# Attention and the first expert block put in one phase, with the expert tiles planned in three stages

**Trace summary.** How to read it: one execution, slowest core, us unless ns; L and a number is a source line. 1 busy time by engine, 2 the same in 40 slices (tenths; PEclk the granted TensorE clock), 3 DMA queues, 4 the chain that set the end, 5 groups by cost and what they waited for, 6 DMA issues and landing times. The chain is left out here.

```text
span 711.8 us, 12422 instructions
## 1 busy us (share of the span) xinstructions
PE 518.4 (73%) x3470; PEld 352.3 (49%) x3471; DVE 386.5 (54%) x1281; ACT 257.3 (36%) x446; POOL 284.4 (40%) x325
## 2 busy tenths in 40 slices
PE   0566799989998986129999238899967930499980
PEld 0333344445453443129999123464534820499980
DVE  1668656878688675504444363972355673144433
ACT  1212134555455473114444614210133620244432
POOL 1237872222121246723454443425311177154452
PEclk9877556999998898559999758999988965699995
DMA  6055111112422121234443400000000013122216
GB/s 170 0 171 179 62 35 35 58 45 69 99 59 61 31 101 39 62 76 134 112 120 107 133 31 0 0 1 0 1 0 0 5 53 82 41 73 67 71 51 177
DMA packets 46460, 46.49 MB, mean 65 GB/s; under 512 B 8597, under 2 KB 39888, under 8 KB 46256
## 3 DMA queue, kind: packets, MB, share of 16 engines
q1 hardware_dynamic: 37952, 32.01, 16.7%
q0 software_dynamic: 4544, 9.35, 4.0%
q10 hardware_dynamic: 3920, 4.59, 1.9%
HBM read 32.20 MB, written 15.65 MB: 67 GB/s over the span
## 5 line engine op out<-in xcount | busy, mean ns | idle before, releaser
L531 POOL DMA_INDIRECT expert_results<-moe_y,moe_targeti x78 | 74.7, 958 | 100.5 <-DVE moe_y L426 94.5
L1047 ACT ACTIVATE at_pt<-ps 128x1024 f32<-128x1024 f32 x80 | 81.5, 1024 | 85.5 <-PE ps L700 80.6
L869 DVE TENSOR_REDUCE at_mx<-ps 128x1 f32<-128x384 f32 (+1 forms) x192 | 88.5, 504 | 27.1 <-PE ps L688 26.6
L686 PE MATMUL ps<-at_hatk,at_hatq 72*128 72x512 bf16 (+3 forms) x256 | 79.8, 354 | 15.1 <-DVE at_mx L869 9.6
L1101 POOL TENSOR_SCALAR_AFFINE_SELECT at_pt<-at_pt 128x512 f32<-128x512 f32 x64 | 39.1, 637 | 128.1 <-ACT at_pt L1047 128.0
L410 DVE COPY moe_w<-moe_w 128x512 f32 x78 | 34.5, 442 | 99.8 <-PE ps L481 69.1
L481 PE MATMUL ps<-moe_xgT,moe_w 128*128 128x128 f32 x624 | 85.6, 282 | 0.0
L491 PE MATMUL ps<-moe_w,moe_hT 128*128 x624 | 83.4, 278 | 0.0
L351 POOL DMA_INDIRECT expert_rows<-r_rows,r_sloti x64 | 62.1, 970 | 45.9 <-DVE r_sloti L236 27.1
L481 PEld LDWEIGHTS ps<-moe_xgT,moe_w 128*128 128x128 f32 x624 | 78.8, 198 | 0.1
L491 PEld LDWEIGHTS ps<-moe_w,moe_hT 128*128 128x128 f32 x624 | 76.8, 194 | 0.2
(11 more groups left out here) (278 smaller groups left out, 851.3 us busy)
## 6 DMA issues: line engine op xcount, KB each, us to landing
moe_xg<-expert_rows SPq DMA_DIRECT2D x78, 64.5 KB
at_hatq<-parts SPq DMA_DIRECT2D x48, 96.0 KB
at_hatk<-parts SPq DMA_DIRECT2D x48, 96.0 KB
moe_w<-moe_w_dram SPq DMA_DIRECT2D x8, 512.0 KB, 4.6
moe_ytok<-expert_results SPq DMA_DIRECT2D x16, 256.0 KB, 4.7
parts<-at_pt ACTq DMA_DIRECT2D x8, 384.0 KB, 3.6
ssm_tables<-ssm_tables_dram SPq DMA_DIRECT2D x35, 86.0 KB
expert_results<-moe_y,moe_targeti POOLq DMA_INDIRECT x78
```

The costliest lines, as they stand in the source:

```text
L531: pool.indirect_dma_start(ys_dram[:, :], bass.IndirectOffsetOnAxis(targeti[:, u:u + 1], 0), y[:, u, :], None).then_inc(s_st[u], 16)
L686: pe.matmul(bankA(n)[:, col:col + (t + 1) * P], hatq[0:MROW, slot, h, t * P:(t + 1) * P], hatk[0:MROW, slot, h, 0:(t + 1) * P], start=True ...
L869: m = dve.tensor_reduce(mx[:, u % 2, t, h:h + 1], bankA(n)[:, col:col + (t + 1) * P], AX.X, ALU.max)
L1047: act.activation(pt[:, u % 2, k, :], chunkB(n).rearrange("p a b -> p (a b)"), ACT.Exp).then_inc(s_e, 1)
```

**Old kernel.**

| | before |
|---|---|
| median of 3 runs, us | 706.69 (704.3 to 707.68) |
| the profiled execution, us | 713.53 (span 711.8) |
| busy, PE / DVE / ACT / POOL, us | 518.4 / 386.5 / 257.3 / 284.4 |
| mean granted clock of PE | 0.829 |
| indirect writes of token rows, both routers | 64, 62.1 us busy on POOL, 970 ns each |
| indirect writes of tile results, both expert layers | 78, 74.7 us busy on POOL, 958 ns each |

**Computes.**

```python
x = x + attn_a(layernorm(x))      # 4 x 512 tokens, 16 heads of 8, causal softmax, output projection
x = x + ffn(layernorm(x))         # 8 experts of 512, the 2 best of each token, silu, gates that sum to 1
x = x + attn_b(layernorm(x))      # spectral mixing with sin/cos tables, its own gates and a GELU MLP
x = x + ffn(layernorm(x))         # the same experts again

# ffn
probs = softmax(x @ Wr.T);  vals, idx = top_k(probs, 2);  w = vals / vals.sum(-1)
out = sum over the 2 chosen experts e of  w_e * (silu(x @ W1[e].T) @ W2[e])
```

**Modification.**

- The expert layer becomes a class whose steps can be issued tile by tile; the first expert layer is issued inside the attention phase, behind the last unit, without a barrier between them. Its buffers lie in memory of attention that is no longer needed.
- The plan is made three times: after two groups (tiles 0 to 8, full tiles alone), after three (tiles 9 to 16), after four (tiles 17 to 38).
- The router of groups 0 and 1 moves into earlier units of attention (the third batch's and the fourth's), with its 16 row writes; groups 2 and 3 are routed behind attention, their steps interleaved with expert tiles on every engine.
- The gates and the set-up of the turn tables (DVE and ACT) move from behind the last tile to behind tile 19.
- The angles of the turn tables, made by POOL ahead of unit 0, are cut into five parts behind units 0 to 4.
- Straight code covers tiles 0 to 23, loops tiles 24 to 35. Transposed rows have one PSUM bank, not two. The router of the last expert layer makes the three plans too, between its own steps.

```diff
+def full_tiles(groups):
+    return max(0, -(-(2 * groups * GT * P - NE * (P - 1)) // P))
+STAGE_GROUPS = (NG - 2, NG - 1, NG)
+FIRST = (0, full_tiles(NG - 2), full_tiles(NG - 1), NSLOT)
...
-    for i in range(8):
+UNROLLED, LOOPED = 24, 36
+    for i in range(begin, UNROLLED):
...
# Router
-    def plan(self, dve):
+    def plan(self, dve, s):
+        at, last = slice(FIRST[s], FIRST[s + 1]), s == STAGES - 1
+        dve.wait_ge(self.s_total, s + 1)
...
+        if s:
+            ch.did(dve.tensor_tensor(change[:, :], tiles[:, :], taken[:, 1:NE + 1], ALU.subtract))
+            ch.link(dve.tensor_tensor(tiles[:, :], tiles[:, :], taken[:, 0:NE], ALU.subtract))
...
+        if not last:
+            ch.link(dve.tensor_scalar(reached[:, 1:NE + 1], self.tiles_upto[:, :], float(n), None, ALU.min))
+            ch.link(dve.tensor_tensor(change[:, :], reached[:, 1:NE + 1], reached[:, 0:NE], ALU.subtract))
+            ch.link(dve.tensor_tensor(taken[:, 0:NE], taken[:, 0:NE], change[:, :], ALU.add))
...
+    def rows_written(self, sp, s, pads=NE):
+        if s == STAGES - 1:
+            sp.wait_ge(self.s_pad, 16 * pads)
+        sp.wait_ge(self.s_scat, 16 * 2 * GT * STAGE_GROUPS[s])
+        sp.wait_ge(self.s_off, 2 * (s + 1))
...
# attention: where the router's steps stand in the units
+        unit = lambda g, k, q: (GROUPS * (q + 1) + g, k)
+        for q in early_groups:
+            ROUTE_DVE |= {unit(2, 2, q): [("moments", q)], unit(2, 4, q): [("normalize", q)],
+                          unit(3, 3, q): [("first_choice", q)], unit(3, 4, q): [("second_choice", q)],
+                          unit(4, 2, q): [("slots", q)]}
+            ROUTE_PE |= {unit(3, 1, q): [("transposes", q)], unit(3, 2, q): [("logits", q)], unit(4, 1, q): [("ranks", q)]}
+        v = UNITS - GROUPS
+        ROUTE_PE[v, 3] = [("totals", 0)]
+        ROUTE_DVE[v, 4] = [("plan", 0)]
...
# PE behind the units
+            expert(0)
             for t in range(TPB):
                 pv(UNITS - 1, t)
-            route("ranks", 2)
-            for r in range(6):
-                tail(B - 1, r)
-            for what in ("transposes", "logits", "ranks"):
-                route(what, B - 1)
-            router.totals(pe)
+            router.transposes(pe, 2)
+            expert(1)
+            tail(B - 1, 0)
+            tail(B - 1, 1)
+            router.logits(pe, 2)
+            expert(2)
+            tail(B - 1, 2)
+            tail(B - 1, 3)
+            expert(3)
+            tail(B - 1, 4)
+            expert(4)
+            router.ranks(pe, 2)
+            tail(B - 1, 5)
+            expert(5)
+            router.totals(pe, 1)
+            expert(6)
+            pe.wait_ge(router.s_off, 4)
+            router.transposes(pe, 3)
+            expert(7)
+            router.logits(pe, 3)
+            expert(8)
+            expert(9)
+            router.ranks(pe, 3)
+            expert(10)
+            router.totals(pe, 2)
+            over_slot_tiles(pe, lambda i, u: experts.tensor(pe, i, u), begin=11)
...
# DVE behind the units: the same order, then
+            router.plan(dve, 2)
+            for i in range(11, 20):
+                expert(i)
+            router.gates(dve)
+            turns.vector_setup(dve)
+            over_slot_tiles(dve, lambda i, u: experts.vector(dve, i, u), begin=20)
+            experts.add_second(dve)
...
# ACT behind the units
+            for i in range(9, 20):
+                expert(i)
             router.gap_exponentials(act)
+            turns.scalar_setup(act)
+            over_slot_tiles(act, lambda i, u: experts.scalar(act, i, u), begin=20)
...
# POOL
-            turns.angles(pool, angle_temp, bias_temp)
...
+                if u < turns.PARTS:
+                    turns.angles(pool, u, angle_temp, bias_temp)
+                if u in SCATTERS:
+                    router.scatter(pool, *SCATTERS[u])
+            expert(4)
+            router.scatter(pool, 2, 0, range(0, 2))
+            expert(5)
+            router.scatter(pool, 2, 0, range(2, 4))
...
+            for i in range(8, 12):
+                expert(i)
+            router.scatter(pool, 3, 0, range(0, 2))
+            expert(12)
...
+            over_slot_tiles(pool, lambda i, u: experts.results(pool, i, u), NSLOT + 4, begin=15)
...
# the router behind the third layer (DVE)
             router.choose(dve, 2)
+            router.plan(dve, 0)
             router.slots(dve, 2)
             router.choose(dve, 3)
+            router.plan(dve, 1)
             router.slots(dve, 3)
-            router.plan(dve)
+            router.plan(dve, 2)
+            router.gates(dve)
```

More of the change, by code:

```diff
@@ L44, with __init__, take, make @@
 ROW = D + 1
+class Carver:
+    def __init__(self, whole):
+        self.whole, self.at = whole, 0
+    def take(self, n):
+        self.at += n
+        return self.whole[:, self.at - n:self.at]
+    def make(self, shape, dt=F32):
+        a = self.take(math.prod(shape[1:])).bitcast(dt)
+        if len(shape) == 3:
+            return a.rearrange("p (a b) -> p a b", a=shape[1])
+        if len(shape) == 4:
+            return a.rearrange("p (a b c) -> p a b c", a=shape[1], b=shape[2])
+        return a
 class Chain:
@@ L95, in later, with over_slot_tiles @@
     return not isinstance(tile, int) or tile >= n
-def over_slot_tiles(engine, step, steps=NSLOT + 3):
-    for i in range(8):
+UNROLLED, LOOPED = 24, 36
+def over_slot_tiles(engine, step, steps=NSLOT + 3, begin=0):
+    for i in range(begin, UNROLLED):
         step(i, i % 4)
-    with engine.Fori(8, 36, 4) as i:
+    with engine.Fori(UNROLLED, LOOPED, 4) as i:
         for u in range(4):
             step(i + u, u)
-    for i in range(36, steps):
+    for i in range(LOOPED, steps):
         step(i, i % 4)
@@ L140, in __init__ @@
         self.tiles_upto = sb("tiles_upto", [1, NE])
+        self.taken = sb("taken", [1, NE + 1])
+        self.reached = sb("reached", [1, NE + 1])
+        self.change = sb("change", [1, NE])
         self.pad_start = sb("pad_start", [1, NE], I32)
[L142 to L145, removed]
+        most = max(b - a for a, b in zip(FIRST, FIRST[1:]))
+        self.passed = sb("passed", [1, most, NE])
+        self.passed_tiles = sb("passed_tiles", [1, most, NE])
+        self.eid = sb("eid", [1, most])
+        self.first_tile = sb("first_tile", [1, most])
         self.eoff = sb("eoff", [1, NSLOT], I32)
@@ L178, in start @@
         self.chain = Chain(dve, self.s_chain)
+        self.chain.did(dve.memset(self.taken[:, :], 0.0))
+        self.chain.did(dve.memset(self.reached[:, 0:1], 0.0))
         self.chain.link(dve.memset(self.before[:, 0, :], 0.0))
@@ L266, in plan, with gates @@
+    def gates(self, dve):
+        ch, gap, gate = self.chain, self.gap, self.gate
         dve.tensor_tensor(gap[:, :], self.top[:, 1, :], self.top[:, 0, :], ALU.subtract).then_inc(self.s_gap, 1)
@@ L341, in numbers, with scatter @@
         pool.wait_ge(self.s_number, 1)
-    def scatter(self, pool, g, k):
+    def scatter(self, pool, g, k, tiles=range(GT)):
         pool.wait_ge(self.s_slot, g + 1)
@@ L349, in scatter @@
             pool.wait_ge(self.s_xn, (g + 1) * GT)
[L350 to L361, removed]
-    with ExitStack() as ctx:
[L363 to L399, removed]
@@ L400, in moe, with last_experts @@
+def last_experts(nc, experts, out):
+    with ExitStack() as ctx:
+        sem = phase_semaphores(nc, ctx, "moe1")
+        experts.begin(sem, {k: ctx.enter_context(nc.sbuf_tensor(f"moe1_{k}", shape, dt))
+                            for k, (shape, dt) in Experts.SHAPES.items()}, staged=False)
+        warm = ctx.enter_context(nc.sbuf_tensor("moe1_warm", [P, 1], F32))
         block = ctx.enter_context(nc.Block())
@@ L458, in _ @@
-            over_slot_tiles(act, step)
-            if turns is not None:
-                turns.scalar_setup(act)
-            for t in range(NT):
-                act.wait_ge(s_res[0][t // GT], 16)
-                act.activation(ytok[:, 0, t, :], ytok[:, 0, t, :], ACT.Copy, scale=gate[:, 0, t:t + 1]).then_inc(s_gated, 1)
+            act.activation(warm[:, :], experts.router.gate[:, 0, 0:1], ACT.Silu)
+            over_slot_tiles(act, lambda i, u: experts.scalar(act, i, u))
+            experts.scale_first(act)
@@ L535, in _ @@
-            for g in range(NG):
-                pool.wait_ge(s_gated, (g + 1) * GT)
-                xt, yg = x[:, g * GT:(g + 1) * GT, :], ytok[:, 0, g * GT:(g + 1) * GT, :]
-                pool.tensor_tensor(xt, xt, yg, ALU.add).then_inc(s_sum, 1)
+            over_slot_tiles(pool, lambda i, u: experts.results(pool, i, u), NSLOT + 4)
+            experts.add_first(pool)
 NH, DH = 16, 8
@@ L548, with attention @@
 SLOTS = 7
+FREED = slice(2, 6)
 MASKED = -1e30
 WIDTH = [S - P * k for k in range(TPB)]
-def attention(nc, ps, x, x_rows, c, consts, att, parts_dram, router, turns, load_moe_weights):
+def attention(nc, ps, x, x_rows, c, consts, att, parts_dram, router, turns, experts, store, load_moe_weights, load_ssm_weights):
```

(181 more changed lines are left out.)

496 lines of the change are left out of this document (281 added, 215 removed).

**Estimate beforehand.** Behind the last exponential it took the router's DVE chain and POOL's row writes as the limit, then full PE in the tiles. Gains and losses 14 - 7 + 6 - 3 - 1 = 9 us gave 697 us, 8 in 10 between 683 and 712.

**After the run.** New time over old: 1.0079, so slower.

| | before | after |
|---|---|---|
| median, us (36 runs each) | 707.77 (699.31 to 716.34) | 713.34 (707.28 to 724.23) |
| ratio, after to before | | 1.0079 (95%: 1.0053 to 1.0105) |
| the profiled execution, us | 713.53 (span 711.8) | 710.12 (span 708.3) |

The kernel became 0.8% slower.

The account below looks back on a forecast made before the run.

Parts of the forecast that it names:

- the routing moved into PE-bound units may cost 3: Attention units that take the routing of groups 0 and 1: an estimated loss of 3 us.
- tile 17 at 62 us behind the last exponential: Behind attention: last slots at 44 us, then row writes, result writes, landing and loading, so tile 17 starts at 62.
- 14 us gained: From the last exponential to the tile stream's end: 103 us instead of 117, as tiles fill PE's nearly idle stretch.
- less 7 for the set-up: Behind tile 19: the set-up, hidden before, holds ACT and with it PE for an estimated 7 us.
- Freeing POOL and the last two units should gain 6: Attention: POOL and the last two units are freed, an expected gain of 6 us.
- The two extra plans in the last router perhaps 1: Router of the last expert layer: two more plans, a loss of perhaps 1 us.
- The rival: Behind attention: interleaved chains stall each other, last slots at 60 us, tile 17 at 78, about 714 us; no chance given.

**Why the prediction was wrong.**

The prediction was 697 us, 9 us faster, in a range of 683 to 712. Measured were 713.3 against 707.8, 0.8% slower.

**Main cause.** The router's steps for groups 0 and 1 now stand inside attention's units 6 to 13, and there they lengthen the units by what they cost on the in-order DVE and more. Units 5 to 13 took 127.2 us, against 100.2 in a profile of the kernel before (105.5 in an earlier one) and 100.5 when these steps were moved behind the last unit, with the waits that go with them. The two units behind these, which lost their router steps, gave 7.2 us back, so the move cost 20 net by the first of these profiles. That used up what the kernel gained elsewhere: 7.0 us at the start, 8.4 in units 0 to 4, 7.5 in the tile stream (from the last exponential to the end of the 39 expert tiles). With 3.2 us lost at the phase's end the two profiles come out even up to the third layer; over 36 executions each the kernel is 5.6 us slower, and where most of these 5.6 us lie no profile shows.

**The step that failed: "the routing moved into PE-bound units may cost 3".** Against these three stand the 27 us measured (22 against the earlier profile of before). The prediction gives no working for the three. The router's matmuls took PE some 4 us there, so three is about PE's share, and nothing is left in it for the steps on DVE. PE was indeed busy for 92% of units 5 to 13 before, but DVE was busy for 81% and stands between PE and its next unit. One unit shows it. The timeline at the end of unit 7 of after: DVE takes the maxima, then the second choice of the router, and only then the negated maxima, for which PE waits.

```profile
168.24 1.29 DVE L1011 TENSOR_REDUCE at_mx<-ps 128x2 f32<-128x512 f32 x2
169.44 0.18 DVE L263 SCALAR_TENSOR_TENSOR r_rest<-r_oh,r_lg 128x32 f32<-128x32 f32 x1
169.66 0.19 DVE L245 TENSOR_REDUCE r_top<-r_rest 128x4 f32<-128x32 f32 x1
...
170.78 0.19 DVE L266 TENSOR_TENSOR r_chosen<-r_oh 128x32 bf16<-128x32 f32 x1
171.00 0.75 DVE L268 TENSOR_TENSOR r_before<-r_before,r_chosen 128x8 bf16<-128x8 bf16 x4
171.67 0.18 DVE L1024 TENSOR_SCALAR at_mh<-at_mx 128x16 bf16<-128x16 f32 x1
...
172.11 0.59 PE L849 MATMUL ps<-c_ident_bf,at_mh 128*8 128x128 bf16 x4 [1.89 <-DVE at_mh L1026]
```

With the routing behind the units the negated maxima follow the maxima at once, in the same unit:

```profile
163.24 1.47 DVE L1010 TENSOR_REDUCE at_mx<-ps 128x2 f32<-128x512 f32 x2 [0.26 <-PE ps L796]
164.75 0.18 DVE L1023 TENSOR_SCALAR at_mh<-at_mx 128x16 bf16<-128x16 f32 x1
```

2.2 us of the router stand in between in after, and PE idles 1.9 us for what comes behind them. PE's waits in the stretch from 130 to 262 us (engine, line, what it waited for: total us, times, longest) of after, and of the second profile of before:

```profile
PE ps L849 <- DVE at_mh L1026: 11.1, 8, 2.3
PE ps L797 <- DVE at_mx L1011: 4.9, 4, 1.2
PE ps L797 <- DVE at_mx L1015: 3.0, 6, 1.1
```
```profile
PE ps L686 <- DVE at_mx L865: 5.0, 4, 1.3
PE ps L686 <- DVE at_mx L869: 2.4, 8, 0.6
PE ps L731 <- DVE at_mh L880: 2.0, 4, 0.9
```

The waits for the negated maxima grow from 2.0 to 11.1 us. In units 5 to 13 of after PE's waits for maxima and negated maxima make 18.1 of its 18.3 idle us, so neither ACT nor POOL, with its row writes, held PE up there. The transposes of the maxima share a PSUM bank with the router now and wait for its steps by name too; but DVE ends these steps ahead of the negated maxima, for which the same transposes wait in any case. That DVE sets the length there was tested by adding work to it alone: with the search for the largest logit repeated, 6.6 us more on DVE for each group, units 7 and 8 grew by 7.3 us and units 11 and 12 by as much.

```profile
131.93:271.51 139.58, 108.78 (x855) 56.09 (x853) 105.27 (x327) 58.22 (x64) 42.55 (x57) 0.82 0.21 58
```

This window of units 5 to 13 with the added work stands against 127.23 us in after, with PE busy for 108.92 and DVE for 92.75: DVE worked 12.5 us longer, PE no longer, and the stretch grew by 12.4, so what was added is idle time of PE. The Trainium skill, page Perfetto Trace Analysis, section Identifying the Most-Contended Engine, calls matmul busy time no good measure of how near PE is to its limit, and names the share of peak and the busy share of weight loads instead, while for DVE the plain busy share will do. In that stretch before, weight loads were busy for 49%, matmuls for 92% and DVE for 81%; by these measures DVE was the fuller engine, and the trace agrees in so far as work added to DVE alone lengthened the stretch one for one.

That is not all of the 27 us. PE idled for 18.3 us in units 5 to 13 of after and for 8.4 before, 9.9 more; the other 17.1 are busy time of PE, of which the router's matmuls make 3 to 4, and the remaining 13 to 14, by subtraction, are attention's own matmuls, which take longer at a lower clock. The windows of units 7, 8 and 13 of after (the clock is the third number from the end):

```profile
157.30:170.00 12.70, 10.22 (x96) 5.81 (x96) 9.93 (x26) 6.68 (x10) 3.41 (x6) 1.00 0.36 85
170.00:184.80 14.80, 11.65 (x87) 5.20 (x86) 10.17 (x35) 5.59 (x6) 2.74 (x5) 0.77 0.30 81
...
239.40:257.60 18.20, 15.76 (x98) 7.96 (x96) 11.51 (x38) 5.59 (x6) 5.46 (x8) 0.63 0.15 45
```

In unit 7 PE was busy for 10.2 of 12.7 us, waiting for DVE in between, at full clock; in unit 8, behind that, the clock was for a part at the lower of its two levels, 1.2 GHz. Over units 5 to 13 the granted clock was 0.98 before and 0.84 after. The size of this part differs from execution to execution: with the set-up moved and attention unchanged, unit 8 took 19.7 us at 0.57, against 14.8 at 0.77 in after. But the clock doesn't fall by chance alone: in the four profiles with the routing in the units it was 0.81 to 0.86 in that stretch, in the four without 0.92 to 0.98. With the routing behind the units it was 0.93, and the units took 100.5 us; before, they took 100.2 at 0.98 with 5.7 us of router steps on DVE in them.

**The tile stream was forecast rightly (tile 17 at 62 us behind the last exponential; 14 us gained, less 7 for the set-up).** The last slots of the router were put at 44 us behind the last exponential and came at 40; tile 17 was put at 62 and came at 63. The tile stream ended 118.1 us behind the last exponential against 125.6 in the second profile of before: 7.5 us gained. Part of that is luck: the sum had the stream end 103 us behind the last exponential without the set-up, and 117 before, and measured were 109.3 and 125.6; both were put too early, and the difference came out right. The set-up behind tile 19 was sized at 7 us: with it put behind the last tile the stream took 109.3 us, 8.8 less, and the kernel's ratio to the kernel before was 1.0016 (0.9964 to 1.0068). Gates and set-up hold ACT from 341.75 to 350.90, in which PE waits 5.9 us; four loads of ACT's function tables, each 1.28 us, are 5.1 us of it. The Trainium skill, page ScalarE: Activation LUTs, section What ACT_TABLE_LOAD costs, gives 1283 ns for the load itself, and the trace agrees; the 1380 ns of draining that it adds is not seen here: the exponential of the gates starts at 343.04, 0.01 us behind the end of its load.

**"Freeing POOL and the last two units should gain 6" was too small.** Units 0 to 4 took 50.8 us instead of 59.2, and the time from unit 14 on was 13.9 instead of 21.2. At most half of the 8.4 us can be put down to POOL. Unit 0 took 13.2 to 13.7 us wherever POOL made all angles ahead of it and 9.5 where it made them in parts; in a profile of before ACT waited 4.7 us for POOL's last angle step before unit 1. The other 4.2 us lie in units 1 and 2, which took 14.1 and 11.5 us at granted clocks of 0.50 and 0.75 before, and 12.1 and 9.3 at 0.72 and 1.00 after; with only the sigmoid of dt moved and the angles left as they were, they took 10.7 and 9.3 at 0.71 and 1.00. No run changed the angles alone.

**What the prediction didn't see.** ACT's first instruction in before is a sigmoid that waits for the last of seven small loads, and the change moves it away. The timeline of before at the start, and of after:

```profile
14.04 0.26 ACT L1240 ACTIVATE tu_om<-tu_dt_row 128x64 f32<-128x64 f32 x1 [9.57 <-DMA tu_log_decay<-ssm_log_decay_dram]
...
15.60 0.30 ACT L984 ACTIVATE at_std<-at_mv,c_eps 128x4 f32<-128x4 f32 x1
```
```profile
7.45 0.30 ACT L1164 ACTIVATE at_std<-at_mv,c_eps 128x4 f32<-128x4 f32 x1
```

This alone, put into the kernel before, brought the first exponential from 86.6 to 79.2 us and the time down by 0.5% (ratio 0.9947, 0.9903 to 0.9991). So the change contains one move that pays without the rest. On the other side the step into the third layer takes 5.7 us instead of 2.5, 3.2 us lost, in which all engines wait for the clearing of the phase's semaphores and a barrier; that one phase now has two phases' semaphores to clear is a reading of the code, and no run tested it.

**"The two extra plans in the last router perhaps 1"**: nothing. POOL's 32 row writes follow each other there at 1.26 us without a gap in either trace, from 567.3 to 607.6 before and from 563.7 to 604.0 after, so the plans are hidden behind them.

**The rival** (the interleaved chains of router and tiles stall each other, last slots 60 us behind the exponentials, 714 us) gave the right total by luck, for the wrong reason: the chains behind attention went as forecast, and the loss was inside attention.

What stays open is how much of the lower clock follows from PE's waits: it was lower behind them, but it also fell in unit 5, which has no router steps, and no run held it fixed.

**What to carry to other kernels.**

Work that is moved from an idle stretch into a busy loop must be priced on every engine that it uses, in the order in which that engine takes it: here 92% busy on PE hid that DVE, at 81%, hands PE its next work, and 6.6 us of small dependent operations there became over 7 us of time. Look for iterations where the engine has a real gap: in the last two units, without a maximum pass, the same kind of steps had cost 7.2 us before, instead of 27. Whether they would have cost less behind the operation that the next engine waits for, instead of ahead of it, no run tested. When a large change moves the time little, take it apart: in the traces this one held a gain of 7 us (a wait at the start), one of 8.8 us thrown away (a set-up that had been hidden), and a loss of 27.

**What the runs showed of the hardware.**

The dependent DVE operations of the router's choices, on 32 columns or reduced from 32 to 4, mostly took 0.18 to 0.19 us each and followed each other at 0.22 us, so at this size a chain's price is about its count of operations. The granted clock of PE differs from one execution of a kernel to the next. These are the windows of units 12 and 13 of the kernel before, in its first profile and in its second:

```profile
223.10:250.80 27.70, 26.03 (x190) 12.78 (x188) 18.48 (x48) 12.17 (x14) 4.89 (x8) 0.77 0.14 40
```
```profile
223.30:246.00 22.70, 20.31 (x190) 11.07 (x188) 18.28 (x48) 12.19 (x15) 4.88 (x8) 1.00 0.17 49
```

The windows with the same 190 matmuls are 27.7 us long at a granted clock of 0.77 and 22.7 at 1.00, and these 5.0 us are most of the 6.8 us between the two spans: a difference as large as the effect that this study explains.
